# Layer 0 of a language-model tower: attention's output and four layer norms laid out by word

### What is the reference?

```python
x = one_hot(ids) @ table                            # 2048 x 128
xn = _layernorm(x)                                  # eps 1e-5
Q, K, V = xn @ Wq.T + bq, xn @ Wk.T + bk, xn @ Wv.T + bv    # viewed as (B * 8, L, 16)
attn = softmax(Q @ K^T * 16 ** -0.5)
context = (attn @ V).reshape(B, L, D)
out = context @ Wo.T + bo + xn
h = _layernorm(out) * gamma + beta + x              # first of the four norms
h = h + experts(_layernorm(h))                      # second: top 6 of 64 experts, and a shared one
h = _layernorm(h)                                   # third, eps 1e-5
xn = layer_norm(h, ln_w, ln_b)                      # fourth, of layer 1, eps 1e-6
```

### What was edited?

The weights' sums of a pair come to lie in the rows that the contexts had (and the reverse), so that one reciprocal serves both heads. When a pair's contexts are written, eight transfers from SBUF to SBUF move them into a tile with the 128 features of a word on partitions, and one matmul over 128 rows gives the output of 128 words, with words on partitions. The first two norms are then taken along the free axis: sum on VectorE, squares with an accumulated sum on ScalarE, root and reciprocal on columns of one or two elements. They run in three parts (tiles 0 and 1, tile 2, tile 3) inside the attention's block, and transposes bring the result back to columns for the router. Behind the experts the third and fourth norm are one pass by word with a joined root, the fourth norm's scale and shift are put in when the tokens are stored, and the four `norm_columns` stages are gone. `att_wo` is loaded as 128 x 128, and three rows (`bo`, `gamma`, `beta`) are loaded spread over the partitions. Lines removed inside `attention0` and `to_tokens` stand in the listing above and are not repeated.

```diff
-def attention0(nc, weights, loaded, ident_f, xn2, onehot, ao, beside):
+def attention0(nc, weights, loaded, ident_f, xn2, words, onehot, lines, lines_loaded, hl, xl, beside):
...
+    TILES = HEADS // 2
+    PARTS = ((0, 2), (2, 3), (3, 4))
...
+        ctx_rows = s.sb("ctx_rows", [D, NP])
+        base, added, scaled, normed, squares = (s.sb(x, [D, TILES, D]) for x in ("base", "added", "scaled", "normed", "squares"))
+        total, nmean, var, rstd = (s.sb(x, [D, 2 * TILES]) for x in ("total", "nmean", "var", "rstd"))
+        eps_col, unread = s.sb("eps", [D, 1]), s.sb("unread", [D, 1])
...
+        tile_ps = [v_ps[:, 0:D], misc_ps[:, 0:D], st_ps[:, 0, 0:D], st_ps[:, 1, 0:D]]
+        turn_ps = [st_ps[:, 2, :], st_ps[:, 3, :], acc_ps[:, 0, :]]
+        moved = [s.sem(f"moved{p}") for p in range(TILES)]
...
                 beside(sp)
+                for p in range(TILES):
+                    sp.wait_ge(S["ctx_ready"], 2 * (p + 1))
+                    for c in range(HEADS):
+                        sp.dma_start(ctx_rows[DH * c:DH * c + DH, p * D:(p + 1) * D].rearrange("p (h i) -> p h i", i=U),
+                                     ctx[:, 2 * p:2 * p + 2, c * U:(c + 1) * U]).then_inc(moved[p], 16)
...
+                def output(p):
+                    pe.wait_ge(moved[p], 16 * HEADS)
+                    pe.wait_ge(S["base_ready"], 2)
+                    nc.tensor.matmul(tile_ps[p], ctx_rows[:, p * D:(p + 1) * D], wo[:], start=True, stop=True,
+                                     skip_group_check=True).then_inc(S["out_ready"], 1)
+
+                def turn(k):
+                    lo, hi = PARTS[k]
+                    pe.wait_ge(S["normed_ready"], k + 1)
+                    for t in range(lo, hi):
+                        mm = nc.tensor.transpose(turn_ps[k][:, (t - lo) * D:(t - lo + 1) * D], normed[:, t, :], ident_f[:])
+                    mm.then_inc(S["normed_turned"], 1)
+
                 for u in range(4):
                     scores(u)
+                pe.wait_ge(S["v_words_ready"], 2)
+                for n, x in enumerate((xn2, words)):
+                    mm = nc.tensor.transpose(v_ps[:, (n + 1) * D:(n + 2) * D], x[:], ident_f[:])
+                mm.then_inc(S["base_turned"], 1)
                 pe.wait_ge(S["v_all_ready"], 2)
                 pe.wait_ge(S["t0_ready"], 2)
                 for u in range(0, UNITS, 2):
...
                     if u + 4 < UNITS:
                         scores(u + 4)
                         scores(u + 5)
+                    if u in (18, 26):
+                        output((u - 18) // 8)
+                output(2)
+                output(3)
+                for k in range(len(PARTS)):
+                    turn(k)
...
+                def deviation(k, second):
+                    lo, hi = PARTS[k]
+                    x, at = (hl, TILES) if second else (added, 0)
+                    n = 2 * k + second + 1
+                    act.wait_ge(S["nmean_ready"], n)
+                    for t in range(lo, hi):
+                        i_ = nc.scalar.activation(squares[:, t, :], x[:, t, :], ACT.Square, bias=nmean[:, at + t:at + t + 1],
+                                                  accum_out=var[:, at + t:at + t + 1])
+                    i_.then_inc(S["squared"], 1)
+                    act.wait_ge(S["squared"], n)
+                    nc.scalar.activation(rstd[:, at + lo:at + hi], var[:, at + lo:at + hi], ACT.Sqrt, scale=1.0 / D,
+                                         bias=eps_col[:]).then_inc(S["std_ready"], 1)
+
+                def keep(k):
+                    lo, hi = PARTS[k]
+                    act.wait_ge(S["normed_turned"], k + 1)
+                    nc.scalar.activation(xl[:, lo * D:hi * D], turn_ps[k][:, 0:(hi - lo) * D], ACT.Copy).then_inc(S["xl_stored"], 1)
+
+                act.wait_ge(S["eps_set"], 1)
+                nc.scalar.activation(unread[:], eps_col[:], ACT.Sqrt)
+                deviation(0, 0)
+                deviation(0, 1)
+                deviation(1, 0)
+                keep(0)
+                deviation(1, 1)
+                deviation(2, 0)
+                keep(1)
+                deviation(2, 1)
+                keep(2)
...
+                V.tensor_tensor(v_all[:, :, :, 2 * DH:3 * DH], v_words[:].unsqueeze(1).broadcast_to([D, HEADS, NB, DH]), by_head,
                                 ALU.mult).then_inc(S["v_all_ready"], 1)
+                V.tensor_copy(v_all[:, :, :, 0:DH], by_head).then_inc(S["v_all_ready"], 1)
+                dve.wait_ge(S["base_turned"], 1)
+                dve.wait_ge(lines_loaded, 48)
+                for x, line in enumerate((bo_row, beta_row)):
+                    V.tensor_tensor(base[:, x, :], v_ps[:, (x + 1) * D:(x + 2) * D], line, ALU.add).then_inc(S["base_ready"], 1)
+
+                def context(pair):
                     dve.wait_ge(S["pv_done"], 2 * NB * (pair + 1))
+                    if pair:
+                        dve.wait_ge(S["ctx_ready"], 2 * pair)
+                    V.reciprocal(rsum[0:64 + DH, :], acc_ps[0:64 + DH, pair % 2, :]).then_inc(S["rsum_ready"], 1)
+                    dve.wait_ge(S["rsum_ready"], pair + 1)
                     for x in range(2):
+                        V.tensor_tensor(ctx[:, 2 * pair + x, :], acc_ps[64 * x + 32:64 * x + 32 + DH, pair % 2, :],
+                                        rsum[64 * x:64 * x + DH, :], ALU.mult).then_inc(S["ctx_ready"], 1)
+
+                def add_words(t):
+                    dve.wait_ge(S["out_ready"], t + 1)
+                    V.tensor_tensor(added[:, t, :], tile_ps[t], base[:, 0, :], ALU.add).then_inc(S["added_ready"], 1)
+
+                def mean(k, second):
+                    lo, hi = PARTS[k]
+                    x, at = (hl, TILES) if second else (added, 0)
+                    n = 2 * k + second + 1
+                    dve.wait_ge(S["hl_ready"] if second else S["added_ready"], hi)
+                    V.reduce_sum(total[:, at + lo:at + hi], x[:, lo:hi, :], AX_X).then_inc(S["total_ready"], 1)
+                    dve.wait_ge(S["total_ready"], n)
+                    V.tensor_scalar(nmean[:, at + lo:at + hi], total[:, at + lo:at + hi], -1.0 / D, None,
+                                    ALU.mult).then_inc(S["nmean_ready"], 1)
+
+                def inverse(k, second):
+                    lo, hi = PARTS[k]
+                    at, n = TILES * second, 2 * k + second + 1
+                    dve.wait_ge(S["std_ready"], n)
+                    V.reciprocal(rstd[:, at + lo:at + hi], rstd[:, at + lo:at + hi]).then_inc(S["rstd_ready"], 1)
+                    dve.wait_ge(S["rstd_ready"], n)
+
+                def first_norm(k):
+                    lo, hi = PARTS[k]
+                    dve.wait_ge(S["nmean_ready"], 2 * k + 1)
+                    for t in range(lo, hi):
+                        V.scalar_tensor_tensor(out=scaled[:, t, :], in0=added[:, t, :], scalar=nmean[:, t:t + 1], in1=gamma_row,
+                                               op0=ALU.add, op1=ALU.mult).then_inc(S["scaled_ready"], 1)
+                    inverse(k, 0)
+                    dve.wait_ge(S["scaled_ready"], hi)
+                    for t in range(lo, hi):
+                        V.scalar_tensor_tensor(out=hl[:, t, :], in0=scaled[:, t, :], scalar=rstd[:, t:t + 1], in1=base[:, 1, :],
+                                               op0=ALU.mult, op1=ALU.add).then_inc(S["hl_ready"], 1)
+                    mean(k, 1)
+
+                def second_norm(k):
+                    lo, hi = PARTS[k]
+                    inverse(k, 1)
+                    for t in range(lo, hi):
+                        i_ = V.tensor_scalar(normed[:, t, :], hl[:, t, :], nmean[:, TILES + t:TILES + t + 1],
+                                             rstd[:, TILES + t:TILES + t + 1], ALU.add, ALU.mult)
+                    i_.then_inc(S["normed_ready"], 1)
+
+                context(0)
+                context(1)
+                dve.wait_ge(S["base_ready"], 2)
+                add_words(0)
+                context(2)
+                add_words(1)
+                mean(0, 0)
+                context(3)
+                first_norm(0)
+                add_words(2)
+                mean(1, 0)
+                second_norm(0)
+                first_norm(1)
+                add_words(3)
+                mean(2, 0)
+                second_norm(1)
+                first_norm(2)
+                second_norm(2)
...
+def to_tokens(nc, ident, onehot, src, hl, scale, shift, h, xn):
+    EPS_1, EPS_2 = 1e-5, 1e-6
     with Scope(nc, "tok") as s:
+        words, centred, scaled, squares = (s.sb(x, [D, NP]) for x in ("words", "centred", "scaled", "squares"))
+        total, nmean, var, rstd = (s.sb(x, [D, NCH]) for x in ("total", "nmean", "var", "rstd"))
+        eps = s.sb("eps", [D, 1])
+        turn_ps, tok_ps = s.ps("turn", [D, 2, CH]), s.ps("tok", [D, 6, CH])
         by_head = lambda ap: ap.rearrange("p (c x t) -> p c x t", x=2, t=HT)
```

(163 more changed lines are left out.)

### Where does the old version spend its time?

The page is one execution under the profiler, slowest core; times in us unless marked ns, Lnnn a source line. Parts: engine busy times, 40 slices in busy tenths (PEclk is TensorE's granted clock), DMA queues, the critical chain, the costliest instruction groups (busy, mean ns, idle before and its releaser), DMA issues. The chain is left out here.

```text
span 1727.5 us, 30501 instructions
## 1 busy us (share of the span) xinstructions
PE 1214.1 (70%) x6899; PEld 723.6 (42%) x6904; DVE 1361.5 (79%) x6966; ACT 680.0 (39%) x1750; POOL 885.4 (51%) x1523
## 2 busy tenths in 40 slices
PE   4649967767878778778877777777777774634442
PEld 2114423213323233233566766766767762212221
DVE  5743444669899898994588888888888885799996
ACT  3312115664654746441433333333333333122331
POOL 1000001059899898994246666666666661045544
PEclk9859978968988989888855555555555556756665
DMA  2001201200000000003600000000000000000000
GB/s 84 1 0 55 64 18 27 59 9 1 0 1 0 1 0 1 0 1 81 98 1 6 0 6 2 4 6 0 6 6 0 6 0 8 1 4 5 6 7 7
DMA packets 73733, 25.12 MB, mean 15 GB/s; under 512 B 55764, under 2 KB 71110, under 8 KB 73462
## 3 DMA queue, kind: packets, MB, share of 16 engines
q1 hardware_dynamic: 73670, 24.48, 6.3%
HBM read 20.27 MB, written 4.19 MB: 14 GB/s over the span
## 5 line engine op out<-in xcount | busy, mean ns | idle before, releaser
L2328 DVE TENSOR_TENSOR_SCAN ls_st<-ls_a,ls_carry,ls_b_ps 128x512 f32<-128x512 f32 x192 | 234.8, 1266 | 25.3 <-ACT ls_a L2241 25.3
L2141 POOL TENSOR_TENSOR ls_qs<-ls_st,ls_qq 128x1024 f32<-128x1024 f32 x96 | 225.4, 2357 | 33.1 <-DVE ls_st L2328 18.0
L2180 PE MATMUL ls_y_ps<-ls_qs,top_ident 128*128 128x512 f32 x384 | 187.7, 638 | 5.0 <-POOL ls_qs L2141 4.8
L1612 ACT ACTIVATE tc_wb<-tc_state_ps 128x34 f32<-128x34 f32 x257 | 51.5, 200 | 323.6 <-PE tc_state_ps L1600 322.9
L2128 POOL TENSOR_TENSOR ls_a<-ls_sig,ls_nk 128x1024 f32<-128x1024 f32 x72 | 169.3, 2351 | 9.3 <-ACT ls_nk L2226 9.3
L1600 PE MATMUL tc_state_ps<-l1t_grad,l1t_up 128*64 128x17 f32 x1024 | 164.2, 268 | 0.0
L2241 ACT ACTIVATE ls_a<-ls_a 128x1024 f32<-128x1024 f32 x96 | 100.9, 1055 | 157.2 <-POOL ls_a L2128 116.1
L1600 PEld LDWEIGHTS tc_state_ps<-l1t_grad,l1t_up 128*64 128x64 f32 x1024 | 153.7, 227 | 0.0
L1588 PE MATMUL tc_p_ps<-tc_wb,l1t_ab 128*64 128x17 f32 x512 | 93.3, 263 | 74.9 <-DVE tc_wb L1688 72.3
L1454 POOL COPY l1t_raw<-l1t_kT 128x32 f32 (+1 forms) x66 | 13.9, 211 | 228.6 <-PE tc_state_ps L1600 228.6
L2180 PEld LDWEIGHTS ls_y_ps<-ls_qs,top_ident 128*128 128x128 f32 x384 | 82.2, 215 | 113.2 <-issue 104.5
(11 more groups left out here) (448 smaller groups left out, 3651.4 us busy)
## 6 DMA issues: line engine op xcount, KB each, us to landing
l_moe_w<-in_moe_w SPq DMA_DIRECT2D x34, 192.0 KB, 2.3
turned_scratch<-tp_token SPq DMA_DIRECT2D x8, 256.0 KB, 3.9
l1t_rows<-turned_scratch SPq DMA_DIRECT2D x8, 256.0 KB, 5.3
emb_ids_i<-in_ids SPq DMA_DIRECT2D x1, 1024.0 KB, 4.8
l1t_raw<-in_cos SPq DMA_DIRECT2D x4, 256.0 KB, 3.4
l1t_tokens<-in_sin SPq DMA_DIRECT2D x4, 256.0 KB, 3.9
hidden_scratch<-l1t_zbar SPq DMA_DIRECT2D x8, 128.0 KB, 3.2
l1t_tokens<-hidden_scratch SPq DMA_DIRECT2D x8, 128.0 KB, 2.1
```

The costliest lines, as they stand in the source:

```text
L2141: nc.gpsimd.tensor_tensor(qs[n % QS][:], st[n % ST][:], qq[:, 2 * p:2 * p + 2, :], ALU.mult).then_inc(S["qs_ready"], 1)
L2180: mm = nc.tensor.matmul(y_ps[:], ident[:], qs[n % QS][:, j, :], start=False, stop=(p == PAIRS_N - 1 and j == 1))
L2328: V.tensor_tensor_scan(st[n % ST][:, j, :], a_[p][:, j, :], b_ps[:, j, :], carry[:, k % NT, 2 * p + j:2 * p + j + 1], ALU.mult, ALU.add).t ...
```

### How long did it take before?

| what | us |
|---|---|
| time, median of 3 (lowest to highest) | 1726.69 (1726.57 to 1728.9) |
| the profiled execution: time, its span | 1729.31, 1727.5 |
| busy: VectorE, TensorE, GpSimd, ScalarE | 1361.5, 1214.1, 885.4, 680.0 |
| granted TensorE clock over the span, share of full speed | 0.695 |
| DMA of 128 KB from issue to landing, median (`l1t_tokens<-hidden_scratch`) | 2.1 |
| DMA of 192 KB from issue to landing, median (`l_moe_w<-in_moe_w`) | 2.3 |

### What was expected?

The prediction took nearly all of layer 0 as one chain of engines waiting in turn. Savings of 31 us ahead of the router and 24 behind the experts summed to 55 us, giving 1671 us, range 1661 to 1681.

### Faster or slower?

The edit saved 3.6% of the run time.

The changed kernel takes 1664.65 us (median of 4, 1663.84 to 1666.58) against 1727.78 for the kernel before (1726.57 to 1728.9): ratio 0.9636, interval 0.962 to 0.9653, 63 us less.

What follows compares the result with a forecast made beforehand.

Steps and rivals of the forecast that it cites:

- Ahead of the router: 31 us predicted: Layer 0 up to the router's start: it would start near 87 us instead of 118.16, 31 us earlier.
- the 87: Predicted start of the router in us, after attention, the last pair's transfers, output matmul and first two norms; 118.16 before.
- the end of the last pair's sums: Attention in layer 0: the weights' sums of the last pair of heads were put at 68.3 us.
- the units would set the pace: Attention in layer 0: with one reciprocal per pair saving four of 3.35 us, attention's units would set the pace.
- The reciprocal and two products behind the sums: Attention's last pair in layer 0: one reciprocal and two products after its sums, put at 4.8 us.
- The eight transfers of the last pair: Ahead of the output matmul: eight issues at 0.43 us and a landing of about 2.1, together 5.7 us.
- The last matmul and the norms behind it: Just ahead of the router: output matmul and the last tile's two norms, estimated at 7.5 us.
- Behind the experts: 24 us predicted: From the experts to layer 0's end: the end would come near 249.5 us, 24 us earlier.
- The first token matmul: Behind the experts: token matmuls would follow copy and turns to 237 us, centring and the cleared one-hot at 238.2.
- The eight were put at about 10 us: Token matmuls behind the experts: up to 15 us at the low clock, about 10 expected as they run densely.
- Layer 1 unchanged: After layer 0: the 1453 us that follow would stay as they are.
- The prediction's one way to end slower: Layer 1, reached sooner, gets a lower TensorE clock and stretches 4%, 58 us or more, to about 1732 us; slower 0.02.

### Why was the prediction right, and where its terms were off?

**The main cause.** The changed kernel is 63 us faster because 60.7 us are gone from layer 0, a chain in which one engine after the other is waited for. Two stretches give most of it: from the last pair's products to the router (25.8 us less) and from the experts to layer 1 (25.9 less). There the norms by word, with sums along the free axis and reciprocals of one or two columns, took the place of norms that are stages of their own, with matmuls and full reciprocals, and the output no longer runs on 512 columns behind the last head. One reciprocal per pair shortens the stretch ahead of that by 7.7 us net. The parts, each put back or made alone:

| part | us of the chain |
|---|---|
| third and fourth norm and token matmuls as one pass by word, alone in the kernel before: from the experts' end to layer 1 | 25.9 |
| first two norms by word; by columns again, in the changed kernel: from the first reciprocal to the router | 19.5 |
| one reciprocal per pair; one per head again, in the changed kernel: from the first reciprocal to the router | 11.5 |
| ahead of the first reciprocal, and from the router to the experts' end | 1.2 |
| left over, 60.7 less the four: the output by word, and what the parts share | 2.6 |

The parts need not add up. With one reciprocal per head put back, the stretch from the first reciprocal to the last product took 36.6 us, 3.8 more than before the change, since transfers, output matmuls and the first norms now stand in it too. So the 11.5 holds beside those parts, and the 2.6 is net of what they cost.

**It was not the full reciprocals alone.** Of the twelve that stood between 46.5 and 258 us before, eight went, 26.8 us at 3.35. With the first two norms by columns put back the router came 19.5 us later, of which two reciprocals are 6.7; the rest is crossings between stages, a table load of 1.28 us and matmuls of two passes at the low clock (2.05 us each). By word the sums run along the free axis on VectorE and ScalarE, and TensorE is crossed once per part.

**Ahead of the router: 31 us predicted, 34.5 measured.** The terms of this sum, 68.3, 4.8, 5.7 and 7.5 us, add up to 86.3 and not to the 87 that the prediction went on with, which is 0.7 of the difference. The term that was most off is the end of the last pair's sums, put at 68.3 us without a working and found at 65.88. Of these 2.4 us, 0.9 lie ahead of the first reciprocal (0.4 of it is one DMA issue less ahead of the very first norm), and 1.5 in attention's units (scores, exponentials and values), whose last sums came 20.3 us after the first reciprocal and not 21.8; which part of the units was put too high cannot be told. That the units would set the pace held: VectorE waited 1.39 us for the second pair's sums and 2.23 for the third's. The units themselves waited for transfers once:

```profile
56.96 0.49 PE L408 MATMUL att_v_ps<-l_att_wo,att_ctx_rows 128*128 128x128 f32 x2 [1.59 <-DMA att_ctx_rows<-att_ctx]
```

The reciprocal and two products behind the sums took 4.8 us, as said. The eight transfers of the last pair were put at 5.7 us, from issues of 0.43 and a landing of 2.1 (which give 5.5), and took 6.3 from the last product (70.68) to the output matmul (76.95). Their rows in the changed kernel, for the transfers' tile from 60 to 84 us:

```profile
L346 SPq DMA_DIRECT2D att_ctx_rows<-att_ctx x19: 585/592/602, 59.8 to 75.1; - x19
...
DMA to landing us min/median/max: 1.7/1.7/2.2
```

An issue took 0.59 us, a landing 1.7: the eight issues in a row are most of the wait, and not the trip. The 0.43 was read from a transfer of another shape. The Trainium skill (DMA: Bandwidth & Descriptors, section "Anatomy of one DMA — SWDGE (gpsimd) path") puts a fixed cost of about 2.0 us, the same for every size, on a transfer issued by GpSimd. These were issued by SyncE, where 8 KB took 1.7 us and 192 KB, before the change, 2.3, so there too most of the time did not go by size. The last matmul and the norms behind it were put at 7.5 us, an estimate without rows, and took 6.75. That this and the transfers' term nearly cancel is luck.

**Regrouping was not what made the output cheap.** Without the transfers, with eight matmuls on 16 rows per pair, the router started 0.9 us sooner after the first reciprocal. The last pair's eight took 3.77 us at a granted clock of 0.51 (2.05 at 1.00 for the pair before), against a wait of 6.3 us and 0.79 of matmul. What saved time, by the rows, is that the outputs of three pairs are done before the last pair's contexts arrive, and that the last has 128 columns and not 512 (14.02 us before); that is argued, as no run put the 512 columns back alone. The Trainium skill (Trainium Kernel Development and Optimization, section Best Practices) says "Always tile to 128 partitions"; here the transfers to 128 partitions cost 0.9 us more than the empty rows, and the measurement decides.

**Behind the experts: 24 us predicted, 25.9 measured.** The first token matmul came where it was put, 3.1 us after the last copy starts. The eight were put at about 10 us and took 8.7, TensorE busy all the time: granted 0.50 for the first 3.2 us, 1.00 for the 5.5 after that. Before, the same sixteen passes took 11.8 us: four at the low clock in 3.75, then three times four in 1.98, each behind 0.69 us of waiting for a PSUM bank to be emptied:

```profile
265.61 1.98 PE L521 MATMUL tok_tok_ps<-l_onehot,tok_turned 128*128 128x512 f32 x4 [0.69 <-ACT top_xn L538]
```

The clock rose about as soon then (after 3.75 us); what the dense order took out is mainly the three waits, 2.1 us.

**Layer 1 unchanged: within what can be told.** The prediction's one way to end slower was a layer 1 that, reached sooner, is granted a lower clock and takes 58 us more. It did not come; by the prediction's own numbers it would have given 1671 + 58 = 1729 us and not 1732, and either is within 0.3% of the kernel before. From its first transfer to the end layer 1 took 1453.7 us before and 1451.6 after, but two executions of the changed kernel differ by 2.9 us there, so the 2 us have no cause here.

### What carries over to other kernels?

Where the windows of a stage show that no engine fills it, count crossings and not busy time: a norm laid out so that its sum runs along the free axis takes sums of 0.3 to 0.4 us and columns of 0.2 instead of two matmuls of 2.05 us and a reciprocal of 3.35. A function whose cost goes by columns, as the reciprocal's did here, is applied once to several heads stacked on partitions. Before data is regrouped to fill the array, price the wait from last product to matmul against the short matmuls themselves.

### What did the runs show of the hardware?

- The reciprocal of 512 columns took 3.35 us on 16, 80 and 128 partitions, that of 128 columns 0.95 us, and of one or two columns 0.15 to 0.17.
- An issue on SyncE's queue took 0.59 us for a transfer of 16 partitions with 2 x 64 elements each, and 0.43 for one column of 128 partitions. Of eight of the former in a row, the last began to be issued 4.4 us behind the first and landed 1.7 us later.
- Sixteen passes of 16 rows by 128 columns took 2.05 us at a granted clock of 1.00 and 3.77 at 0.51.
